# Scores of the next head issued ahead of the query products of the head after it, in a fused decoder layer

## The diff under test

On TensorE, the scores of head n+1 stand before the query product (and rotation product) of head n+2 within a step. On ScalarE, the cast of the query product and the rotation copies come behind all four exponentials, where the cast stood ahead of them and the copies in their middle. On VectorE, the low part of the query product comes behind the row maxima. The steps below zero keep their order, and so does the ring of banks.

```diff
@@ TensorE
                     if 0 <= n < N:
                         turn_probs(n)
+                    if 0 <= n < N - 1:
+                        scores(n + 1)
                     for m in queries_in(n)[:1]:
                         queries(m)
-                    if 0 <= n < N - 1:
-                        scores(n + 1)
@@ ScalarE
-                    for k in queries_in(n)[:1]:
-                        nc.scalar.copy(qlat[0][:, k % 2, :], full(("q", k))).then_inc(q_hi, 1)
+                    if n < 0:
+                        for k in queries_in(n)[:1]:
+                            nc.scalar.copy(qlat[0][:, k % 2, :], full(("q", k))).then_inc(q_hi, 1)
...
-                    softmax_exp(n + 1, lambda: rotate(m // 2) if m in queries_in(n) and m % 2 == 0 else None)
+                    softmax_exp(n + 1, lambda: None)
+                    if n >= 0:
+                        for k in queries_in(n)[:1]:
+                            nc.scalar.copy(qlat[0][:, k % 2, :], full(("q", k))).then_inc(q_hi, 1)
+                    if m in queries_in(n) and m % 2 == 0:
+                        rotate(m // 2)
@@ VectorE
-                    for k in queries_in(n)[:1]:
-                        queries_low(k)
                     if n < 0:
+                        for k in queries_in(n)[:1]:
+                            queries_low(k)
                         absorbed_low(n)
                     if 0 <= n + 1 < N:
                         maxima(n + 1)
+                    if n >= 0:
+                        for k in queries_in(n)[:1]:
+                            queries_low(k)
```

## The computation

```python
c_q = x @ w_q_down                                  # 384 wide
q_nope = (c_q @ w_q_up_nope) per head               # 128 wide
q_rope = rope(c_q @ w_q_up_rope) per head           # 64 wide
c_kv = x @ w_kv_down;  k_rope = rope(x @ w_k_rope)
q_lat = q_nope @ w_uk[head]                         # the "query product", weights absorbed
scores = (q_lat @ c_kv.T + q_rope @ k_rope.T) / sqrt(192)
probs = softmax(where(causal, scores, min))
out = ((probs @ c_kv) @ w_uv[head].T) @ w_out       # summed over heads
```

## Baseline

| | before |
|---|---|
| time of the profiled execution | 2518.2 us |
| its span | 2516.4 us |
| TensorE (PE) busy | 2459.9 us, 98% |
| VectorE (DVE) busy | 1722.9 us, 68% |
| ScalarE (ACT) busy | 1539.0 us, 61% |
| GpSimd (POOL) busy | 572.9 us, 23% |
| PE share of the chain of waits | 84% |
| query products, L603, 1152 matmuls | 298.6 us |
| rotation products, L620, 576 matmuls | 141.0 us |

### Profiler output for the unedited kernel

The page is one execution under the profiler, slowest core; times in us unless marked ns, Lnnn a source line. Parts: engine busy times, 40 slices in busy tenths (PEclk is TensorE's granted clock), DMA queues, the critical chain, the costliest instruction groups (busy, mean ns, idle before and its releaser), DMA issues.

```text
span 2516.4 us, 37890 instructions
## 1 busy us (share of the span) xinstructions
PE 2459.9 (98%) x13656; PEld 2114.9 (84%) x13656; DVE 1722.9 (68%) x3539; ACT 1539.0 (61%) x3281; POOL 572.9 (23%) x480
## 2 busy tenths in 40 slices
PE   8999999999999999999999999999999999989998
PEld 6888888888888888888888888888888888867886
DVE  4566666656777776556777765556777776778886
ACT  5655556664666665555665665655666666657874
POOL 2211101220121222221121131311112211255552
PEclk9999999999999999999999999999999999999999
DMA  8344444444323235423323245335323243351232
GB/s 312 111 161 147 143 161 152 144 144 141 121 97 97 90 131 181 140 100 122 110 90 99 89 146 195 117 111 176 106 76 105 91 143 115 112 161 68 77 136 107
DMA packets 168984, 322.42 MB, mean 128 GB/s; under 512 B 20320, under 2 KB 78432, under 8 KB 166240
## 3 DMA queue, kind: packets, MB, share of 16 engines
q1 hardware_dynamic: 168800, 320.00, 38.0%
HBM read 250.74 MB, written 69.21 MB: 127 GB/s over the span
## 4 chain that ended last, share of the span: by engine, by line
PE 84%; ACT 7%; DVE 4%; POOL 2%; issue 2%; POOLq 0%; DVEq 0%
PE ps L730 24%; PE ps L603 10%; PE ps L744 9%; PE ps L817 6%; PE ps L587 5%; PE ps L620 5%; PE ps L704 3%; PE ps L674 3%; PE ps L672 3%; PE ps L675 3%; PE ps L673 3%; PE ps L671 3%; PE ps L694 2%; PE ps L764 2%; PE ps L782 1%
## 5 line engine op out<-in xcount | busy, mean ns | idle before, releaser
L730 PE MATMUL ps<-wvo,outT 128*128 128x512 f32 x3072 | 744.9, 396 | 7.2 <-DVE cq L1305 3.3
L730 PEld LDWEIGHTS ps<-wvo,outT 128*128 128x128 f32 x3072 | 566.1, 188 | 136.1 <-issue 13.7
L941 ACT ACTIVATE prob<-ps,nmax 128x512 f32<-128x512 f32 (+3 forms) x512 | 268.1, 526 | 343.3 <-DVE nmax L1250 338.3
L1325 DVE TENSOR_TENSOR y<-ps,y 128x512 f32<-128x512 f32 x512 | 329.2, 680 | 61.5 <-PE ps L730 58.4
L1625 POOL TENSOR_TENSOR r_turn<-r_turn,sin 128x512 f32<-128x512 f32 x64 | 82.8, 1293 | 991.5 <-ACT r_turn L920 991.5
L603 PE MATMUL ps<-cq,wabs 128*128 128x512 f32 x1152 | 298.6, 403 | 0.3 <-DVE cq L1305 0.3
L948 ACT ACTIVATE prob<-prob,rinv 128x512 f32<-128x512 f32 (+3 forms) x512 | 246.2, 552 | 59.7 <-DVE rinv L1502 59.7
L744 PEld LDWEIGHTS ps<-pT,kv 128*128 128x128 f32 x1536 | 245.3, 188 | 35.4 <-DVE y L1325 4.8
L744 PE MATMUL ps<-pT,kv 128*128 128x512 f32 (+3 forms) x1536 | 262.1, 320 | 7.5 <-DVE y L1325 4.1
L1250 DVE TENSOR_REDUCE nmax<-ps 128x1 f32<-128x512 f32 (+3 forms) x512 | 251.6, 491 | 17.5
L603 PEld LDWEIGHTS ps<-cq,wabs 128*128 128x128 f32 x1152 | 208.1, 190 | 39.8 <-issue 0.6
(11 more groups left out here) (172 smaller groups left out, 4532.5 us busy)
## 6 DMA issues: line engine op xcount, KB each, us to landing
wvo<-keep_o SPq DMA_DIRECT2D x192, 512.0 KB, 5.2
wabs<-keep_q SPq DMA_DIRECT2D x288, 192.0 KB, 2.5
keep_o<-wvo SPq DMA_DIRECT2D x64, 512.0 KB, 5.3
wv_raw<-wvp SPq DMA_DIRECT2D x16, 1152.0 KB, 6.9
keep_q<-wabs SPq DMA_DIRECT2D x96, 192.0 KB, 2.8
pw_raw<-wdm SPq DMA_DIRECT2D x30, 512.0 KB, 3.7
wq_raw<-wqp SPq DMA_DIRECT2D x32, 256.0 KB, 2.6
y<-x SPq DMA_DIRECT2D x4, 2048.0 KB, 10.7
```

What stands on the lines that cost most here:

```text
L730: last = nc.tensor.matmul(dst, outT[oi][:, p % 2, hh, P * i:P * i + P], wvo[wi][:, hh, SEQ * g:SEQ * g + SEQ], start=(hh == 0 and c == 0), ...
L941: nc.scalar.activation(prob[:, PCOL[i]:PCOL[i] + P * (i + 1)], ps[:, bk, c0:c0 + P * (i + 1)], ACT.Exp, bias=nmax[:, i:i + 1], accum_out=r ...
L1325: nc.vector.tensor_tensor(dst, full(name), dst, ALU.add).then_inc(drained[bank_of(name)], 1)
```

## A guess before measuring

The prediction took TensorE to bound the kernel. Its terms summed as 2517.5 - 3 + 6 + 7 = 2527 us, taken as 2525 because some stalls would be hidden, with a range of 2512 to 2540.

## Measured

The edit cost 2.0% of the run time.

The changed kernel takes 2566.77 us (median of 4 runs, 2565.62 to 2568.13), the kernel before on the same chip 2517.45 us (2516.84 to 2518.64). The ratio is 1.0196 with a 95% interval of 1.0178 to 1.0213: 49.3 us slower. The mean granted TensorE clock was 0.995 of its upper level (2.4 GHz) in both profiled executions, so the clock is not the cause.

A forecast was written before the change was run, and what follows sets the result against it.

The forecast's parts named there:

- The bound and the gain: TensorE, busy 2459.9 of 2516.4 us, bounds the kernel; shortening its waits for late probabilities and late-freed banks gains 3 us.
- Three pairs of steps in which ScalarE has extra casts, 2 us each: In three odd steps with extra casts, even-head scores wait some 2 us for rotated queries' low parts: 6 us in all.
- Some 15 plain pairs (no cross-attention, no projections), 0.5 us each: In plain pairs the rotation chain ends about 0.5 us behind the turned probabilities: some 15 pairs, 7 us in all.
- Pairs with cross-attention or projections lose nothing: In these pairs TensorE has 3 us or more of other work, so they lose nothing.
- the rotation product 3 us later: In a plain pair the rotation product, now behind the scores on TensorE, ends about 3 us later.
- the copies 0.5 later: In a plain pair the rotation copies, now behind the exponentials on ScalarE, come some 0.5 us later.
- The first batch, left at nothing: Pairs of the first batch have about 2 us of other TensorE work and more casts; their loss was put at 0.
- Some stalls will be hidden: Over the whole kernel, some stalls will be hidden, so the sum of 2527 us was taken as 2525.

## Looking back

### Why the prediction missed

The forecast was 2525 us within 2512 to 2540, most likely slower; the time is 2566.77. The direction was right and the size far off.

**Main cause.** Scores for even heads need the rotated queries' low parts, and the move took away the query product (2.3 us) that had covered them. TensorE's wait there rose from 0.7 us in all to 28.6. Taken away, by letting those score products read another operand of equal size, the kernel came to 24.9 us over before from 49.3 over. So half of the loss is this wait. The other half is in the even steps, where the rotation is made: its copies on ScalarE come later and hold what follows on ScalarE, and PSUM banks. In the steps that lose most they end 1.4 us late, behind the cast of the query product, its low part and VectorE's product with the cosines, which the change put behind the exponentials. With the change in the even steps alone the kernel took 2536.42 us, 19.8 over; with the rotation product put ahead of the scores in that kernel, and its cosine product and copies early again, 2512.90 us, 2.5 under.

**The bound and the gain.** The forecast took TensorE for the bound, and 3 us of its small waits for won. TensorE does bound the kernel. The gain did not come: the 1.3 us for late probabilities stayed, and the 4.1 us for which the value products had waited for output additions went, but their other waits grew from 3.3 us to 12.5.

**Three pairs of steps in which ScalarE has extra casts, 2 us each.** Right: the scores stand 1.70 us behind the transpositions in each. But there TensorE already had another wait later in the step, which this one hid, so in the step's time such a step became 0.4 us shorter.

**Some 15 plain pairs (no cross-attention, no projections), 0.5 us each.** Right in mechanism; the term of 7 us was too small. Five lost 0.7 us each, and five late pairs of the last batch 1.0 to 1.8 us each, 8.0 in all: 11.4 us in ten pairs. One cause is GpSimd's scaling of weights in three of the late ones, which stretched a subtraction of 0.69 us to 1.71.

**Pairs with cross-attention or projections lose nothing.** This step failed. They carry 19.7 of the 36.2 us by which the scores start late in batches 2 to 4. The argument counted only the rotation chain against TensorE's extra work. The chain was indeed early: ScalarE's casts were done 4.4 us ahead of the last transposition in some of these pairs. But VectorE works through its fixed program in order, and the low parts stand behind output additions and cross-attention work that end with TensorE's own products. A pair with more TensorE work does not give them more lead. The moment they end was in the trace before, 0.4 to 1.6 us behind the start of the last transposition in most such pairs, and there the query product covered it. With the low parts moved ahead of the last output addition, 9.1 of these 19.7 us went. Most of the rest is in pairs with projections, in which a GpSimd operation stretched one of the subtractions (last section).

**The even steps.** They are missing from the sum altogether, and lost 18.9 us. The forecast did put the rotation product 3 us later (3.2 measured) and the copies 0.5 later. Measured, the copies end 0.3 us later in most even steps, but 1.4 us or more in four steps of a batch; the forecast did not follow the query product's cast and low part, behind which the cosine product and so the copies now stand. And it carried the delay only to the next scores, not to the work behind on ScalarE nor to the bank that the copies free. In one even step of each of two batches the value product waited 3.0 us for the key rotation's copies, and the output products waited up to 1.0 us for the rotation's own bank.

**The first batch, left at nothing.** It lost 2.1 us.

**Some stalls will be hidden.** The forecast took 2 us off its sum for this. In the odd steps 7.5 us of older waits are gone (4.1 at the value products, 3.4 at the projections), but the sum was short by 40.

### What to carry to other kernels

When a product moves ahead of another in a fixed program, list everything it reads and take from the trace the moment at which each operand was ready, in every kind of step: an operand with no recorded wait may have had 2 us of cover, and that cover is what the move spends. Then follow the product that went back through all engines behind it, as engines that work through a fixed program pass its delay on to unrelated casts and to the banks these free. To shorten such a deadline, signal each half of the operand by itself (22.7 us of the 49.3 came back here); to move the last producer up in its engine's program can cost more than it brings (14.6 us worse here).

### What the runs showed of the hardware

A VectorE subtraction of two SBUF operands doesn't get past a GpSimd operation that reads SBUF and is under way. Timeline rows of VectorE and GpSimd, of a projection pair in the changed kernel, and then of the same pair with the low parts placed ahead of the last output addition:

```profile
994.65 2.47 DVE L1331 TENSOR_TENSOR y<-ps,y 128x512 f32<-128x512 f32 x4
...
995.42 2.39 POOL L1651 TENSOR_TENSOR pw_lo<-pw_raw,pw_hi 128x1024 fp32r<-128x1024 f32 x1 [3.12 <-ACT pw_hi L1050]
...
997.15 1.93 DVE L1221 TENSOR_TENSOR q_rope<-r_sum,q_rope 64x512 fp32r<-64x512 f32 x2
```

```profile
1000.15 2.38 POOL L1651 TENSOR_TENSOR pw_lo<-pw_raw,pw_hi 128x1024 fp32r<-128x1024 f32 x1 [3.12 <-ACT pw_hi L1050]
...
1001.27 2.52 DVE L1221 TENSOR_TENSOR q_rope<-r_sum,q_rope 64x512 fp32r<-64x512 f32 x2
```

The GpSimd operation ends at 997.81 and 1002.53 us. The two subtractions take 1.93 us together in the first kernel, begun 0.66 us ahead of that end, and 2.52 in the second, begun 1.26 us ahead; the pairs end 1.27 and 1.26 us behind it. Begun 0.6 us earlier, the work ended no earlier: the first subtraction's recorded time includes its wait. The four output additions (y), which read one operand from PSUM, ran at 0.62 us apiece (2.47 / 4), though the last two of them and part of the second fell in the time of the same GpSimd operation. The Trainium skill has this in "SBUF — State Buffer", section "SBUF: two separate sides": the port pair that VectorE and GpSimd share is an exclusive lock, taken by a VectorE operation with two SBUF inputs against a GpSimd one that reads SBUF. The trace agrees on both points, with 1.93 us for what takes 1.40 without GpSimd. It also agrees on the last condition: begun during a GpSimd memset, which reads nothing, the same subtraction took 0.69 us in the changed kernel and ended 0.03 us before the memset did.
